# A graph network on one core: the second part of the masked attention on GpSimd, and two TensorE products moved ahead of the neighbours

## The diff under test

`mask_second(i)`, the subtraction that writes `amask_lo`, goes from VectorE to GpSimd in the even iterations i = 2 to 14; there it stands behind the factors of the two layer norms and ahead of `build_lr(i + 1)`. The odd iterations keep it on VectorE. On TensorE, in the same even iterations, the infinite point and the reset product now stand between the aggregate and the neighbours; before, they stood behind the neighbours. The programs of ScalarE and SyncE are unchanged.

```diff
@@ gpsimd
+            def mask_second(i):
+                pool.wait_ge(amask_hi_ready, i - 1)
+                pool.tensor_tensor(amask_lo[:], amask[:], amask_hi[:].bitcast(F32), ALU.subtract).then_inc(amask_split, 1)
...
                 if i >= 2:
                     scale_shift(i, LN2_SLOTS, ln2_factors(i))
+                if i % 2 == 0 and in_parts(i):
+                    mask_second(i)
                 build_lr(i + 1)
@@ vector
                 if even:
                     v_infinite(q)
                     conv_sum(q, 1)
-                    if in_parts(i):
-                        mask_second(i)
@@ tensor
                 if in_parts(i):
                     aggregate(i, i - 1)
-                    if not even:
-
-                        x_reset_gate(i)
+
+                    if even:
+                        point_infinite(q)
+                    x_reset_gate(i)
                 neighbours(i)
                 if i >= 1 and not in_parts(i):
                     aggregate(i, i - 1)
...
-                if even:
+                if even and not in_parts(i):
                     point_infinite(q)
...
-                if even or not in_parts(i):
+                if not in_parts(i):
                     x_reset_gate(i)
```

## The computation

```python
def layer0(x, mask, ...):                       # mask = adj
    h = relu(bn1(conv1d(xT, conv1_w)))
    x_conv = relu(bn2(conv1d(h, conv2_w, pad=8)) + xT)          # 17 taps
    s = x @ w_se.T + b_se
    A = exp(-(|s_n|^2 + |s_m|^2 - 2 s_n.s_m)) * mask            # masked attention
    x_nmp = A @ relu(x @ w_msg.T + b_msg)                       # the neighbours
    gi = concat(x_conv, x_nmp) @ w_ih.T + b_ih
    gh = x @ w_hh.T + b_hh
    r, z = sigmoid(gi_r + gh_r), sigmoid(gi_z + gh_z)
    return (1 - z) * tanh(gi_n + r * gh_n) + z * x
def layer1(x, adj, ...):
    h = (1 + eps) * x + adj @ x                                 # the aggregate
    return relu(h @ W1 + b1) @ W2 + b2
x = layernorm(x + layer0(x, adj))
x = layernorm(x + layer1(x, adj))
```

## The kernel as it stood

| | before |
|---|---|
| median of 3 runs | 406.12 us |
| profiled execution, its own time | 407.2 us |
| its span | 405.4 us |
| TensorE matmuls busy | 384.0 us (95%) |
| VectorE busy | 356.4 us (88%) |
| ScalarE busy | 271.1 us (67%) |
| GpSimd busy | 188.3 us (46%) |
| mean granted TensorE clock | 0.993 |

### Profiler output for the unedited kernel

The page is one execution under the profiler, slowest core; times in us unless marked ns, Lnnn a source line. Parts: engine busy times, 40 slices in busy tenths (PEclk is TensorE's granted clock), DMA queues, the critical chain, the costliest instruction groups (busy, mean ns, idle before and its releaser), DMA issues.

```text
span 405.4 us, 7107 instructions
## 1 busy us (share of the span) xinstructions
PE 384.0 (95%) x2354; PEld 337.4 (83%) x2354; DVE 356.4 (88%) x754; ACT 271.1 (67%) x538; POOL 188.3 (46%) x349
## 2 busy tenths in 40 slices
PE   7999987999999999999999999999999999999984
PEld 7889876888889988888889988888889987888753
DVE  6789878899988998899988998899988997795796
ACT  2566456567686777767686777767686777757263
POOL 4162024274544818273554827273554827281624
PEclk9999989999999999999999999999999999999999
DMA  8912112030302112030303012302002020000001
GB/s 233 219 29 41 40 27 53 0 79 27 79 26 54 26 45 62 27 78 28 78 27 68 23 35 59 81 0 65 14 26 54 17 64 2 26 1 27 0 27 52
DMA packets 66441, 19.47 MB, mean 48 GB/s; under 512 B 59699, under 2 KB 66246, under 8 KB 66278
## 3 DMA queue, kind: packets, MB, share of 16 engines
q1 hardware_dynamic: 66110, 17.77, 18.9%
q10 hardware_dynamic: 168, 1.12, 0.8%
q0 software_dynamic: 128, 0.13, 0.4%
HBM read 14.82 MB, written 4.19 MB: 47 GB/s over the span
## 4 chain that ended last, share of the span: by engine, by line
DVE 42%; PE 35%; issue 11%; ACT 7%; POOL 4%; DVEq 0%; POOLq 0%; ACTq 0%
PE ps L1419 6%; PE ps L1421 6%; PE ps L1420 6%; PE ps L1627 6%; DVE yc L1063 5%; DVE st L1144 3%; DVE st L1150 3%; DVE r_t L1135 2%; DVE yT L1137 2%; DVE g L1012 2%; DVE r_t L1127 2%; DVE r_t L1130 2%; POOL rstd L579 2%; DVE amask L1106 2%; ACT x L800 2%
## 5 line engine op out<-in xcount | busy, mean ns | idle before, releaser
L1419 PE MATMUL ps<-v_hi,w_hi 128*128 128x256 f32 x272 | 81.8, 301 | 1.9 <-DVE v_lo L1035 1.9
L1420 PE MATMUL ps<-v_lo,w_hi 128*128 128x256 f32 x272 | 78.2, 288 | 0.0
L1421 PE MATMUL ps<-v_hi,w_lo 128*128 128x256 f32 x272 | 78.1, 287 | 0.0
L619 POOL TENSOR_TENSOR r_t<-xT,r_t 128x512 f32<-128x512 f32 x15 | 19.2, 1279 | 96.5 <-ACT r_t L777 96.5
L1419 PEld LDWEIGHTS ps<-v_hi,w_hi 128*128 128x128 f32 x272 | 52.1, 191 | 5.2 <-DVE v_lo L1035 2.1
L1420 PEld LDWEIGHTS ps<-v_lo,w_hi 128*128 128x128 f32 x272 | 52.1, 192 | 0.4
L1421 PEld LDWEIGHTS ps<-v_hi,w_lo 128*128 128x128 f32 x272 | 52.1, 192 | 0.0
L586 POOL TENSOR_TENSOR late<-x,b_row 128x512 f32<-128x512 f32 x14 | 18.2, 1297 | 37.6 <-DVE v_t L1001 37.6
L1063 DVE SCALAR_TENSOR_TENSOR yc<-m_pm,ls,yc 128x512 f32<-128x512 f32 x48 | 34.7, 765 | 0.0
L579 POOL TENSOR_TENSOR rstd<-var,minus_half 128x4 f32<-128x4 f32 x29 | 33.9, 1169 | 0.0
L1627 PE MATMUL ps<-adjT,x 128*128 128x256 f32 x128 | 31.0, 385 | 3.0 <-ACT x L800 2.2
(11 more groups left out here) (222 smaller groups left out, 1158.1 us busy)
## 6 DMA issues: line engine op xcount, KB each, us to landing
adj_sq<-in_adj_dram SPq DMA_DIRECT2D x64, 128.0 KB, 2.8
out_dram<-late SPq DMA_DIRECT2D x15, 256.0 KB, 2.1
x_in<-in_x_dram SPq DMA_DIRECT2D x48, 64.0 KB, 2.4
late<-in_L_gnn_conv_w_dram ACTq DMA_DIRECT2D x1, 1088.0 KB, 5.5
x_in<-in_x_dram SPq DMA_DIRECT2D x4, 256.0 KB, 5.8
ih_nat<-in_L_gnn_w_ih_dram SPq DMA_DIRECT2D x1, 384.0 KB, 3.9
gin<-in_L_gnn_W_dram SPq DMA_DIRECT2D x2, 128.0 KB, 3.3
out_dram<-late SPq DMA_DIRECT2D x2, 128.0 KB, 1.7
```

The lines of the kernel that those rows point to most:

```text
L1419: pe.matmul(dst, w_hi[:, block_, :], moving_hi, start=start, stop=False)
L1420: pe.matmul(dst, w_hi[:, block_, :], moving_lo, start=False, stop=False)
L1421: return pe.matmul(dst, w_lo[:, block_, :], moving_hi, start=False, stop=stop)
```

## Expected

TensorE was taken to bound the kernel, with no slack to win delays back. Seven changed iterations at 3.1 us each, the 1.7 us wait included, add 22 us to 406.1: 428 us, range 417 to 434.

## On the chip

The kernel now needs 6.2% more time.

| | before | after |
|---|---|---|
| median, 4 runs each | 406.31 us | 431.44 us |
| ratio after / before | | 1.0619 (95%: 1.0581 to 1.0656) |
| span of the profiled execution | 405.4 us | 429.5 us |
| TensorE matmuls busy | 384.0 us (95%) | 388.7 us (90%) |
| VectorE busy | 356.4 us (88%) | 360.2 us (84%) |

A forecast was written before the change was run, and what follows sets the result against it.

The forecast's parts named there:

- The wait for the hidden-gate copy: TensorE, ahead of the infinite point: waits about 1.7 us for ScalarE to copy out the bank, at 138.09 to 138.77.
- The queue behind the neighbours: ScalarE and VectorE behind xn_hi: 4.31 us from xn_lo to xc_lo, so conv gates start 3.1 us late, first wait included.
- The sum: Whole kernel: seven changed iterations at 3.1 us each, 22 us on 406.1, 428 us; 418 if only the 1.7 us wait stays.
- GpSimd's subtraction: GpSimd, seven even iterations: takes perhaps 2.5 us instead of VectorE's 1.24, starts near 135.2, ready long before it is read.
- The rival to the other side: VectorE's queue: v_lo, h_lo, xc_lo 1.24 us earlier, copy in time; half a microsecond per iteration, 402.5 us; faster 0.04.

## Afterwards

### Why the prediction was right

**The outcome.** 428 us (417 to 434) was forecast, slower with a chance of 0.92; measured were 431.44 us against 406.31. The main cause is the new place of the infinite point on TensorE. With the new order alone, and the subtraction back on VectorE, the kernel took 431.26 us, so the order by itself gives the whole loss. With only the reset product ahead of the neighbours it took 408.34 us against 406.51, so the rest of the order's loss, some 23 us by difference, is the infinite point's.

**The wait for the hidden-gate copy: right.** The prediction read that the infinite point writes a bank which ScalarE empties only behind `h_hi` (the rounded part of the aggregate's result), and that the neighbours had filled that time. In the trace after, the infinite point starts 3.24 us behind the aggregate's start; before it was 3.25. The move made it no earlier and left TensorE idle. About 1.7 us each had been forecast. From start to start it is 1.70 us (3.24 less 1.54, the place where the product behind the aggregate had begun before); the profile's idle time, which counts from the modelled end of the aggregate, is 1.4 us each and 9.5 in total. With the copy ahead of `h_hi` on ScalarE (and the subtraction on VectorE) the order took 421.72 us instead of 431.26.

**The queue behind the neighbours: right.** The prediction let the rounded part of the neighbours (`xn_hi`) follow them on ScalarE, and behind it on VectorE its rest (`xn_lo`), the sums, the transpose and `xc_lo`, the operand of the conv gates, at their old distances; it had the conv gates 3.1 us later. They are 3.12 us later (12.08 us behind the aggregate, from 8.96), with a wait of 1.28 us for `xc_lo`. ScalarE and VectorE run in order and idle meanwhile (3.97 us ahead of `xn_hi`, 2.22 ahead of `xn_lo`). This is the larger part: 15 us stay when the wait for the copy is gone. Inside this step two slips of 0.2 us cancelled each other. The infinite point and the reset product were given 2.0 us and take 2.2 (141.62 to 143.84), and the neighbours were given 1.8 us until `xn_hi` and take 1.6 (143.84 to 145.45).

**The sum: one term too small.** 7 x 3.1 = 22 us were forecast; the medians differ by 25.1 and the two traces by 24.1, of which this is the account. The six stretches from one changed iteration's aggregate to the next one's grew by 2.8 to 3.6 us, 3.2 on average. The stretch from the aggregate of the last changed iteration to the end of the kernel grew by 5.1 us. That iteration holds the transpose of the last pair's distance operands between the hidden layer and the gates, and the transpose waited another 2.01 us for the infinite sum (the VectorE operation that adds the infinite point to the convolution), which stands in the same late queue on VectorE. The prediction had given all seven one price.

**GpSimd's subtraction: the duration wrong, the conclusion right only in this order.** 2.5 us were estimated from an operation on half the elements; it took 3.24 us (3.07 to 3.25). The prediction's rival also took it that VectorE is simply relieved of 1.24 us. It is not: one VectorE operation beside the subtraction is held up by about 1.9 us (2.62 instead of 0.72). In the changed kernel both are hidden, since the neighbours start 2.65 us behind the end of the subtraction and VectorE idles for `xn_hi`. With the old order they are not hidden: the subtraction on GpSimd alone took 418.01 us against 406.71. So the two halves of the change, 25 us and 11 us by themselves, cost 25 us together.

**The rival to the other side** was that a shorter VectorE queue would bring `v_lo` (of the infinite point's operand), `h_lo` (of the aggregate's) and `xc_lo` 1.24 us forward and the copy in time. Only the first came: `v_lo` started 0.16 us behind the aggregate instead of 1.37. The operation held behind it used that up and more, so `h_lo` started at 4.81 instead of 3.84. The copy's time was set by ScalarE's wait for the aggregate and did not move: 2.41 us behind the aggregate's start, before 2.43.

### What to carry to other kernels

Work moved ahead of other work in an in-order queue helps only if it can start there: look up when its own last operand, or its bank, comes free, and compare with where it started before. Here it started at the same time and only pushed back the product whose result two other in-order engines were waiting for. And an operation given from VectorE to GpSimd is not simply taken off VectorE when both read two SBUF tensors at the time: price it by both engines. It also shifts what follows on GpSimd, which can then fall beside another VectorE operation. Do not add the parts of a change whose costs lie in each other's idle time.

### What the runs showed of the hardware

VectorE and GpSimd held each other up. With only the subtraction moved, GpSimd's subtraction of 128x1024 elements from two SBUF tensors took 2.87 us in one iteration, and a VectorE operation of 0.45 us with two SBUF inputs (`v_lo`) that began 0.56 us behind it took 2.61: it ended 0.30 us after GpSimd's. In the kernel after, `v_lo` kept its 0.44 us, GpSimd's took 3.25, and the next VectorE operation with two SBUF inputs (`ev`) was held instead, to 0.59 us after GpSimd's end. So one of the two went first and the other waited for nearly all of its length; 1.24 us of VectorE work became 2.7 to 3.25 us on GpSimd and 1.9 to 2.2 us of waiting on VectorE. The Trainium skill, "SBUF — State Buffer", section "Who interferes with whom", says the same: the two engines share a pair of SBUF ports, a VectorE instruction with two SBUF inputs contends with a GpSimd instruction that reads SBUF, and the second one blocks rather than slows. The traces agree with it.

The start that the profile shows for GpSimd's operation does not tell which of the two goes first, as in both cases it lies about 0.6 us ahead of `v_lo`. What was running on VectorE then was the pair of sums `yc`, also with two SBUF inputs:

```profile
137.21 1.41 DVE L1070 SCALAR_TENSOR_TENSOR yc<-m_pm,ls,yc 128x512 f32<-128x512 f32 x2
```

They end at 138.62, 0.68 us after GpSimd's shown start. If GpSimd's operation could begin only when VectorE let go, then it ran for 2.2 us in both cases: here from the end of `v_lo` (138.98) to 141.19, and with only the subtraction moved from the end of `yc` (137.11) to 139.33. That is an estimate from these ends; no run has the subtraction without VectorE beside it.

It goes the other way round too. In the kernel before, a small GpSimd operation beside VectorE's subtraction (135.86 to 137.10) took 1.19 us and ended 0.08 us after it; in the kernel after, the same operation took 0.21 us. The lines are of before and after:

```profile
135.99 1.19 POOL L557 TENSOR_TENSOR lr<-s_sq,lr 128x12 fp32r<-128x12 f32 x1
...
142.90 0.21 POOL L557 TENSOR_TENSOR lr<-s_sq,lr 128x12 fp32r<-128x12 f32 x1
```

The Trainium skill, "GPSIMD Engine Reference", section "Engine selection", puts two-input elementwise work on GpSimd at about twice VectorE's time; here the same subtraction took 3.24 us against 1.23, 2.6 times, with the standstill in it, and 1.8 times by the estimate of 2.2 us.
